# Query tiles of two units, keys by halves, and three waits moved in a gated cross-attention block

**Profile.** How to read it: one execution, slowest core, us unless ns; L and a number is a source line. 1 busy time by engine, 2 the same in 40 slices (tenths; PEclk the granted TensorE clock), 3 DMA queues, 4 the chain that set the end, 5 groups by cost and what they waited for, 6 DMA issues and landing times.

```text
span 529.1 us, 7851 instructions
## 1 busy us (share of the span) xinstructions
PE 495.6 (94%) x2663; PEld 357.2 (68%) x2663; DVE 340.5 (64%) x542; ACT 251.7 (48%) x457; POOL 232.5 (44%) x245
## 2 busy tenths in 40 slices
PE   4898898999999999989799999999999999999994
PEld 3864664666666666554447888888888888888883
DVE  6784785888897889897705257552675437652224
ACT  1176474888887887877733222331231222322210
POOL 6565453756565574622304342246215362161222
PEclk9999697999999999998979999999999999999998
DMA  6857578899987878871302020040201300022002
GB/s 170 162 139 189 137 190 184 235 248 237 244 242 162 239 213 225 224 204 67 108 17 105 15 81 0 11 145 3 79 0 40 119 0 0 0 81 79 1 0 82
DMA packets 39698, 61.85 MB, mean 117 GB/s; under 512 B 4640, under 2 KB 24688, under 8 KB 39152
## 3 DMA queue, kind: packets, MB, share of 16 engines
q1 hardware_dynamic: 38240, 59.58, 41.5%
q10 hardware_dynamic: 1424, 1.84, 1.6%
HBM read 35.40 MB, written 17.04 MB: 99 GB/s over the span
## 4 chain that ended last, share of the span: by engine, by line
PE 71%; DMA 11%; DVE 10%; SPq 4%; issue 2%; ACT 1%; POOL 0%; DVEq 0%; ACTq 0%; POOLq 0%
PE gu_ps L1264 29%; PE acc_ps L1286 15%; PE o_ps L1106 10%; DMA q_st<-m_rows 8%; PE t_ps L1092 7%; DVE negmax L706 5%; PE s_ps L1075 5%; PE gu_ps L1277 2%; DMA x_ring<-x 2%; SPq L343 2%; PE tr_ps L1114 1%; PE tr_ps L1081 1%; SPq L325 1%; DVE m_rows L745 1%; DVE m_rows L747 1%
## 5 line engine op out<-in xcount | busy, mean ns | idle before, releaser
L928 ACT ACTIVATE probs<-t_ps 128x512 f32<-128x512 f32 x256 | 147.8, 597 | 44.1 <-PE t_ps L1092 33.0
L706 DVE TENSOR_REDUCE negmax<-s_ps 128x4 f32<-128x1024 f32 x128 | 150.5, 1218 | 6.3 <-PE s_ps L1075 3.3
L1264 PE MATMUL gu_ps<-xt_hi,w_sb 128*128 128x512 f32 x328 | 129.8, 396 | 0.4 <-DVE hid L856 0.4
L1264 PE MATMUL gu_ps<-xt_lo,w_sb 128*128 128x512 f32 x328 | 129.7, 395 | 0.0
L1092 PE MATMUL t_ps<-q_st,keys 68*128 68x512 f32 x256 | 111.1, 454 | 11.7 <-DMA q_st<-m_rows 7.5
L645 POOL TENSOR_TENSOR hid_lo<-hid,hid_hi 128x512 fp32r<-128x512 f32 x44 | 56.9, 1293 | 138.3 <-ACT hid_hi L1026 120.2
L851 DVE SCALAR_TENSOR_TENSOR silu<-th,gu_ps 128x512 f32<-128x512 f32 x44 | 30.2, 687 | 99.4 <-ACT th L1018 99.4
L1075 PE MATMUL s_ps<-keys,q_st 65*128 65x256 f32 x512 | 84.1, 287 | 2.4 <-DMA q_st<-qt_parts 1.5
L1075 PEld LDWEIGHTS s_ps<-keys,q_st 65*128 65x128 f32 x512 | 79.0, 193 | 9.8 <-DVE negmax L706 3.0
L1018 ACT ACTIVATE th<-gu_ps,half_gs 128x512 f32<-128x512 f32 x44 | 30.2, 687 | 101.3 <-PE gu_ps L1264 88.8
L1264 PEld LDWEIGHTS gu_ps<-xt_hi,w_sb 128*128 128x128 f32 x328 | 61.6, 188 | 16.2 <-issue 0.8
(11 more groups left out here) (83 smaller groups left out, 452.1 us busy)
## 6 DMA issues: line engine op xcount, KB each, us to landing
q_st<-qt_parts SPq DMA_DIRECT2D x120, 128.0 KB, 4.4
w_scratch<-weights SPq DMA_DIRECT2D x16, 528.0 KB, 4.8
w_sb<-w_scratch SPq DMA_DIRECT2D x16, 528.0 KB, 5.5
x_scratch<-x_ring SPq DMA_DIRECT2D x8, 512.0 KB, 3.8
c_res<-x_scratch SPq DMA_DIRECT2D x4, 1024.0 KB, 5.2
out<-y_sb SPq DMA_DIRECT2D x16, 256.0 KB, 2.0
x_ring<-x SPq DMA_DIRECT2D x7, 512.0 KB, 6.8
k_raw<-ctx_t SPq DMA_DIRECT2D x28, 128.0 KB, 3.0
```

What stands on the lines that cost most here:

```text
L706: dve.tensor_reduce(negmax[u % 2][:, 4 * t:4 * t + 4], s_ps[t % 2][:, :, :], AX.X, ALU.max, negate=True).then_inc(max_done, 1)
L928: act.activation(probs[n % PSLOTS][:, :], t_ps[j % 2][:, :], ACT.Exp, scale=RSCALE).then_inc(exp_done, 1)
L1264: mm = pe.matmul(gu_ps[slot][:, half, :], as_kind(w[:, k, i * P:(i + 1) * P]), as_kind(part[:, k, :]), start=(k == 0 and part is xt_hi), s ...
```

**Old kernel.**

| | before |
|---|---|
| median of 3 runs | 531.62 us (531.19 to 537.55) |
| profiled execution, its own time | 530.85 us |
| its span in the profile | 529.1 us |
| TensorE busy | 495.6 us (94%) |
| VectorE, ScalarE, GpSimd busy | 340.5, 251.7, 232.5 us |
| granted TensorE clock, mean | 0.968 |
| packets of the DMA queues | 39698, 61.85 MB |

**Computes.**

```python
x = x + tanh(g_xattn[0]) * attention(layernorm(x), ctx, ctx)   # 32 heads of 16, 8 key/value heads
x = x + tanh(g_ffn[0]) * ffn(layernorm(x))

scores = einsum('bkgsd,bktd->bkgst', qh, kh) / sqrt(16)
out    = einsum('bkgst,bktd->bkgsd', softmax(scores), vh)
ffn(x) = ((silu(x @ gate_w.T * gate_s) * (x @ up_w.T * up_s)) @ down_w.T) * down_s   # 512 -> 1408 -> 512
```

**Patch.** A query tile now holds two units (a pair), in the order depth, head, row block, unit, row; `qt_parts` has the same order, so that a pair's part goes in two transfers with 2 KB in a packet instead of 1 KB. Three pair tiles stand in place of five unit tiles, and a pair is sent in even units. The keys of a batch are loaded by halves into a raw tile of half the size; the second half of the first batch lies in the tile `attn[1]` for the time. The moments of x come behind the divisions in VectorE's order, and the x of batch three is loaded one unit earlier. TensorE awaits the low rows of chunk one after six shifted products of the last unit instead of ahead of it. `down_gate` shares `down_row`'s place.

```diff
-QSLOTS = 5
+QSLOTS = 3
+def moments_in(b, k):
+    if b == 0:
+        return [(2, t) for t in range(ST)] if k == 1 else []
+    if b == 1 and k == 0:
+        return [(3, t) for t in range(ST)]
+    if k == 3 and b + 3 < B:
+        return [(b + 3, 0)]
+    return [(b + 2, 1)] if k == 0 and b + 2 < B else []
...
-        qt_parts = [sb(att, f"qt_parts{h}", [P, 2, 2, S], F32R) for h in range(2)]
-        k_raw = sb(att, "k_raw", [ZROW, KV, T])
+        qt_parts = [sb(att, f"qt_parts{h}", [P, 2, ST, 2, P], F32R) for h in range(2)]
+        k_raw = sb(att, "k_raw", [ZROW, UKV, T])
-        q_tiles = {n: sb(att, f"q_st{n}", [DROWS, UH, S], F32R) for n in q_order}
+        q_tiles = {n: sb(att, f"q_st{n}", [DROWS, UH, ST, 2, P], F32R) for n in q_order}
...
+        def send_part(engine, m, part):
+            rows = qt_parts[m % 2][:, part, :, :, :].rearrange("p t j w -> p (t j w)").bitcast(F32)
+            for r in range(2):
+                at = r * 2 * D + part
+                into = q_st[m % QSLOTS][at:at + 2 * D - 1:2, :, :, :, :].rearrange("d h t j w -> d h (t j w)")
+                engine.dma_start(into.bitcast(F32), rows).then_inc(q_in[m % QSLOTS], 16)
...
-            def pass_q(u):
-                b, k = divmod(u, UNITS)
-                c, j = divmod(k, 2)
-                if u >= QSLOTS:
-                    waited(sp, sp_passed)
-                    sp.wait_ge(t_done, 2 * PAIRS * (u - QSLOTS + 1))
-                for part, done in enumerate((qt_hi_done, qt_lo_done)):
-                    waited(sp, sp_passed)
-                    sp.wait_ge(done, 2 * b + c + 1)
-                    rows = qt_parts[c][:, part, j, :].bitcast(F32)
-                    for r in range(2):
-                        ...
+            def pass_pair(m):
+                if m >= QSLOTS:
+                    waited(sp, sp_passed)
+                    sp.wait_ge(t_done, 2 * PAIRS * 2 * (m - QSLOTS + 1))
+                waited(sp, sp_passed)
+                sp.wait_ge(qt_hi_done, m + 1)
+                send_part(sp, m, 0)
+                waited(sp, sp_passed)
+                sp.wait_ge(qt_lo_done, m + 1)
+                send_part(sp, m, 1)
...
                 if u == 0:
                     place_maxima(1)
                     sp.wait_ge(keys_done, 2)
-                    load_k(1)
-                if u + 4 < ALL:
-                    pass_q(u + 4)
+                    load_k(1, 0)
+                if k % 2 == 0 and u + 4 < ALL:
+                    pass_pair(u // 2 + 2)
...
+                if k == 1 and not last:
+                    sp.wait_ge(keys_done, 2 * b + 3)
+                    load_k(b + 1, 1)
                 if k == 3 and norming:
-                    sp.wait_ge(keys_done, 2 * (b + 2))
-                    load_k(b + 2)
+                    sp.wait_ge(keys_done, 2 * b + 4)
+                    load_k(b + 2, 0)
...
             def next_x(b, k):
-                if k == (1 if b else 2):
+                if k == 1:
...
-                if k == 3 and b + 3 < B:
-                    batch_moments(b + 3, 0, True)
-                if k == 0 and 1 <= b < B - 2:
-                    batch_moments(b + 2, 1, False)
...
-                if u == 1:
-                    for t in range(ST):
-                        batch_moments(2, t, t == 0)
                 if u + 1 < ALL:
                     maxima_rows(u + 1)
...
                     divide(u - 1, (k - 1) % UNITS, 1)
+                for ahead, t in moments_in(b, k):
+                    batch_moments(ahead, t, t == 0)
...
                   # shifted product: the unit's half of the pair tile
-                          q_st[u % QSLOTS][0:DROWS, UG * i:UG * i + UG, :].rearrange("p g s -> p (g s)"),
+                          q_rows(u)[0:DROWS, UG * i:UG * i + UG, :, u % 2, :].rearrange("p g t w -> p (g t) w"),
...
-                pe.wait_ge(c_lo_done, 2)
-                step(LAST, UNITS - 1, False, True, lambda q: gate_up(0, 0, (q,)))
+                def first_quarter(q):
+                    if q == 0:
+                        pe.wait_ge(c_lo_done, 2)
+                    gate_up(0, 0, (q,))
+                step(LAST, UNITS - 1, False, True, first_quarter)
```

More of the change, by code:

```diff
@@ L147, in build @@
         down_row = sb(top, "down_row", [P, E])
-        down_gate = sb(top, "down_gate", [P, E])
         low_words = [sb(top, f"low_words{h}", [P, HALF], BF16) for h in range(2)]
@@ L167, in build @@
         qt = sb(att, "qt", [P, 2, S])
-        qt_parts = [sb(att, f"qt_parts{h}", [P, 2, 2, S], F32R) for h in range(2)]
-        k_raw = sb(att, "k_raw", [ZROW, KV, T])
-        q_order = [(ALL + n) % QSLOTS for n in range(QSLOTS)]
-        q_tiles = {n: sb(att, f"q_st{n}", [DROWS, UH, S], F32R) for n in q_order}
+        qt_parts = [sb(att, f"qt_parts{h}", [P, 2, ST, 2, P], F32R) for h in range(2)]
+        k_raw = sb(att, "k_raw", [ZROW, UKV, T])
+        q_order = [(ALL // 2 + n) % QSLOTS for n in range(QSLOTS)]
+        q_tiles = {n: sb(att, f"q_st{n}", [DROWS, UH, ST, 2, P], F32R) for n in q_order}
         q_st = [q_tiles[n] for n in range(QSLOTS)]
@@ L233, in build @@
         k_in = sem("k_in")
+        k_first_in = sem("k_first_in")
         k_hi_done = sem("k_hi_done")
@@ L297, in build @@
         attn_units = [tile[:, :, :].rearrange("p st (k i g d) -> p k g st i d", k=UNITS, i=PAIRS, g=UG) for tile in attn]
+        k_first = attn[1][0:ZROW, :, :].rearrange("p st (v t) -> p (st v) t", t=T)
         def by_depth(row):
@@ L303, in by_head, with queries_in, q_rows, unit_rows @@
             return row.rearrange("p (k h d) -> p k h d", k=UNITS, d=D)
+        def queries_in(u):
+            return q_in[u // 2 % QSLOTS], 64 * (u // 2 // QSLOTS + 1)
+        def q_rows(u):
+            return q_st[u // 2 % QSLOTS]
+        def unit_rows(c, part, j):
+            return qt_parts[c][:, part, :, j, :].rearrange("p t j w -> p j t w")
+        def send_part(engine, m, part):
[4 more added lines that the diff above has]
+                engine.dma_start(into.bitcast(F32), rows).then_inc(q_in[m % QSLOTS], 16)
+        qt_rows = qt[:, :, :].rearrange("p j (t w) -> p j t w", w=P)
         def waited(engine, passed):
@@ L318, in load_x, with load_k @@
                 sp.dma_start(x_ring[b % XSLOTS][:, :, :], x_view[b]).then_inc(x_in[b % XSLOTS], 16)
-            def load_k(b):
+            def load_k(b, h):
                 for r in range(2):
@@ L324, in load_k @@
                         at = r * 2 * D + part
-                        sp.dma_start(k_raw[at:at + 2 * D - 1:2, :, :], kt_view[b]).then_inc(k_in, 16)
+                        sp.dma_start(k_raw[at:at + 2 * D - 1:2, :, :],
+                                     kt_view[b][:, h * UKV:(h + 1) * UKV, :]).then_inc(k_in, 16)
             def load_v(b):
                 sp.dma_start(v_raw[:, :, :], v_view[b]).then_inc(v_in, 16)
-            def pass_q(u):
-                b, k = divmod(u, UNITS)
-                c, j = divmod(k, 2)
-                if u >= QSLOTS:
+            def pass_pair(m):
+                if m >= QSLOTS:
                     waited(sp, sp_passed)
-                    sp.wait_ge(t_done, 2 * PAIRS * (u - QSLOTS + 1))
-                for part, done in enumerate((qt_hi_done, qt_lo_done)):
-                    waited(sp, sp_passed)
-                    sp.wait_ge(done, 2 * b + c + 1)
-                    rows = qt_parts[c][:, part, j, :].bitcast(F32)
-                    for r in range(2):
-                        at = r * 2 * D + part
-                        sp.dma_start(q_st[u % QSLOTS][at:at + 2 * D - 1:2, :, :].bitcast(F32),
-                                     rows).then_inc(q_in[u % QSLOTS], 16)
+                    sp.wait_ge(t_done, 2 * PAIRS * 2 * (m - QSLOTS + 1))
[5 more added lines that the diff above has]
+                send_part(sp, m, 1)
             def place_maxima(u):
                 sp.wait_ge(m_copied, u + 1)
-                sp.dma_start(q_st[u % QSLOTS][HIROW:DROWS, :, :].bitcast(F32),
+                sp.dma_start(q_rows(u)[HIROW:DROWS, :, :, u % 2, :].rearrange("m h t w -> m (h t) w").bitcast(F32),
                              m_rows[u % 2][:, :].bitcast(F32)).then_inc(m_in[u % 2], 16)
@@ L364, in store_x1, with pass_first_high @@
                 sp.dma_start(x1w_view[b], x_ring[b % XSLOTS][:, :, :]).then_inc(x1_stored, 16)
[L366 to L376, removed]
+            def pass_first_high(c):
+                sp.wait_ge(qt_hi_done, c + 1)
+                send_part(sp, c, 0)
             sp.dma_start(x_ring[0][:, 0, :], x_view[0, :, 0, :]).then_inc(x_first[0], 16)
@@ L381, in _ @@
             for n in range(QSLOTS):
-                sp.dma_start(q_st[n][ZROW:SROWS, :, :].bitcast(F32), o_sb[0:UH * S // P, 0:P]).then_inc(q_zeroed[n], 16)
+                sp.dma_start(q_st[n][ZROW:SROWS, :, :, :, :].rearrange("z h t j w -> z h (t j w)").bitcast(F32), o_sb[0:2 * UH * S // P, 0:P]).then_inc(q_zeroed[n], 16)
             sp.dma_start(gates[:, 0:1], g_xattn.partition_broadcast(P)).then_inc(gates_in, 16)
```

(60 more changed lines are left out.)

**Forecast.** TensorE, busy 94% of the span, was taken to bound the kernel, so only its pauses in attention and the slow clock after them could be won: 8.3 + 4 + 3 - 2 = 13 us, giving 518 us, between 506 and 530 us.

**Effect.** The edit cost 9.9% of the run time.

The change makes the kernel slower: 587.54 us median (584.47 to 589.72) against 534.59 us for the kernel before, a ratio of 1.0985 with a 95% interval of 1.0876 to 1.1093.

A forecast was written before the change was run, and what follows sets the result against it.

The forecast's parts named there:

- a pause behind the moments of x: 4.1 us pause before the transpose at line 1114, said to go, with the slow clock behind it; 8.3 us won.
- a wait for the low rows of the feed-forward stage's first chunk: TensorE's 2.4 us wait, moved behind six more products, and 3.4 us of slow clock around it; 4 of 5.8 us won.
- the start: First unit of attention: it now waits for the tile of two units, an estimated 2 us more.
- the third term: TensorE's waits in attention for the maxima rows, 7.5 us in nine places; 3 us counted as won.
- the worst stretch: 24 us long, with waits for maxima rows; lost 2.7 us idle and 3.4 us by the clock at 0.86.
- The way to the other side: 1 MB of queries delays maxima rows in even units: 14 waits of 2.6 us, 545 us; slower by over 2%: 0.09.
- The first two terms: Pause of 4.1 us before line 1114's transpose and 2.4 us wait for low rows, with slow clock: 8.3 and 4 us won.

**Why the prediction was wrong.**

The prediction was 518 us, and the kernel took 587.5 us against 534.6 us. It was a sum of four terms: -8.3 us for a pause behind the moments of x, -4 us for a wait for the low rows of the feed-forward stage's first chunk, -3 us for the waits on maxima rows, +2 us for the start.

**The main cause.** SyncE hands over the queries of two units, 1 MB, in one go ahead of the 24 KB of maxima rows that the next unit's first product needs. TensorE's waits for these rows grew from 7.5 us in nine places to 40.8 us in 13, and by the mean clock (0.968 to 0.924) a slow clock cost 27.6 us more, some of it within the waits. The rows are held in two ways: in five units they stood ready for 8.6 us in all while SyncE was still handing over, and behind 12 of the 14 pairs they took 4.9 to 7.3 us to land, where those with no queries ahead of them took 2.7 to 2.9 us. With the pair alone sent in two halves, one in each unit, the changed kernel took 547.2 us; with only the order of the two swapped, rows first, 552.2 us (547.4 and 548.1 us in its shorter executions); and the kernel before, with two units' queries sent together and nothing else, took 565.7 us instead of 534.6 us.

**The step that failed is the third term.** The prediction said that in odd units no query transfer stands before the maxima rows any more and in even units twice as much does, and counted half of the worst stretch, 3 us, as won. That is a sum over bytes, as if the rows had slack on average. They had next to none: in the kernel before, from 60 to 260 us, the rows landed at most 0.8 us before the product that reads them. The chain of work that ended last runs, between 94 and 140 us (start, us, what), through three of the six transfers of rows:

```profile
96.74 3.42 DMA q_st<-m_rows
...
124.74 3.49 DMA q_st<-m_rows
...
131.73 3.64 DMA q_st<-m_rows
```

In the last two cases TensorE's wait was only 0.17 and 0.28 us: the rows landed just as they were needed, so what is added ahead of them becomes a wait. In the units that the change relieved of queries the rows landed 0.4 to 1.5 us before their use, and that time was not used. The profile's page of the kernel before put 8% of the chain, about 42 us, on this transfer, beside waits of 7.5 us; the prediction read the waits and not the chain.

**The way to the other side was named, and priced without the clock.** The prediction set 14 waits of 2.6 us, 36 us, against gains of up to 22 us, at 545 us, with a chance of 9% for slower by over 2%. The waits came to 40.8 us, so their total was about right, though by 13 waits of 0.4 to 6.1 us and not by equal ones of 2.6 us. But each of the nine that lasted 2.4 us or more is followed by four microseconds at a granted clock of 0.50, a cost which the prediction had counted for the old waits and left out for the new ones. And the gains set against them were 11.9 us, not 22.

**The first two terms were right in their sum.** With the moved waits alone (moments of x, low rows), the kernel before took 522.8 us, 11.9 us less, where 8.3 + 4 = 12.3 us was forecast; the stretch that had run at a clock of 0.81 and 0.50 ran at 1.00. The two were not measured apart, and a new wait of 4.8 us in ten places came with them.

**The start was mis-sized.** The first product with the values begins at 36.0 us instead of 31.7 us, 4.3 us later and not 2; no row had been given for the 2 us. TensorE's wait for the first query tile grew from 1.5 to 3.8 us, and the scores behind it run at a lower clock.

**What the larger packets brought.** No time of the DMA engines: SyncE's queue moved the same 59.58 MB in 30480 packets instead of 38240, and its packets took 37.4% of 585.0 us, 218.8 us of 16 engines, after 41.5% of 529.1 us, 219.6 us. The Trainium skill (DMA: Bandwidth & Descriptors, section Bandwidth) advises to batch transfers to 1 MiB; its table is for loads from device memory, and no gain from larger batches shows in this trace, where the queries go from one on-chip tile to another, in transfers of 256 KB instead of 128 KB.

**What stays open.** With the burst split, 547.2 us are still 24 us over the 522.8 us of the moved waits alone. 4.6 us of it is the start (the first product with the values begins at 36.1 us against 31.5 us); 12.2 us of waits for maxima rows remain (8.5 us there), and the mean clock is 0.963 against 0.983. Nearly all of the 12.2 us are four waits at the ends of third units. With the second half of the keys sent one unit later the time stayed (1.0285 against 1.0286); in the one execution profiled, a long one, these four waits were gone and seven had come one unit later. That points to the 256 KB of keys, but no run took them out or loaded them whole with pair tiles, so how much of the 24 us is theirs, and how much that of the pair tiles, stays open.

**What to carry to other kernels.**

Before transfers are bundled, look for a small transfer that is issued behind them and read on the critical path. If the chain of waits runs through it while the wait itself is short, it has little slack, and what is handed over ahead of it becomes a wait; a bundle twice as large every second step then costs a wait in that step, and the step without one gives back only what slack it can use. Put the small transfer ahead of the bundle, or spread the bundle over the steps, and price a new wait with the slow clock that follows it.

**What the runs showed of the hardware.**

A transfer on another engine's queue did not pass what had been handed over before. The 24 KB of maxima rows, issued by ScalarE at 130.8 us with nothing ahead of them on its queue, started their packets at 135.2 us, after 2.2 MB that SyncE had handed over since 125.5 us: 3.7 us after the end of their issue, where a unit earlier, with the DMA engines free, it was 0.6 us. With the rows sent from ScalarE the changed kernel took 597.9 us instead of 587.5 us, though that run also changed SyncE's pace and sent the rows about 1.1 us after they were ready. The Trainium skill (DMA: Bandwidth & Descriptors, section Issuing engines are not separate DMA queues) says that transfers of all issuing engines run on the same 16 DMA engines, and that issuing from several saves only issue time; the trace agrees with it. The same page of the Trainium skill (section Queues, rings and completion order) has each DMA engine take turns between queues, packet by packet; the 3.7 us between the end of the issue and the first packet do not show that here.

Half as many packets for the queries did not shorten the packets' time: all packets of SyncE's queue took 219.6 us of 16 engines before and 218.8 us after.

Waits of a few microseconds cost TensorE its clock. After each of the nine waits of 2.4 to 6.1 us for maxima rows in the changed kernel, the granted clock was 0.50, the 1.2 GHz level, over the next four microseconds, though TensorE was busy in all of them; after waits of 1.4, 1.6 and 2.3 us it was 0.58, 0.69 and 0.57. In the longest ones it fell before the wait was over: 0.66 in the last four microseconds of the wait that ended at 134.0 us.
